# Two independent halves behind a loop: alternating phases replaced by a written order of finer steps

### Which function is being tuned?

```python
x = x + L0_xattn(layernorm(x), ctx_1024)   # 16 heads of 8, softmax over 1601 context rows
x = x + L0_attn(layernorm(x))              # 16 heads, self attention over 64 tokens
x = x + L0_ffn(layernorm(x))               # rotary attention, rmsnorm, shared + 8 routed experts (top 2), rmsnorm
x = x + L1_xattn(ctx_1024, layernorm(x))   # linear attention masked, norm, linear attention to ctx, norm, ffn, norm
x = x + L1_attn(layernorm(x))              # masked self attention
x = x + L1_ffn(layernorm(x))               # quantized linear, conv over 3 tokens, silu, quantized linear
return x
```

### What does the change do?

Each generator gets further yield points, with the value 1, ahead of most of its waits. `phase` runs a generator on to its next `yield 0`, so everything outside the woven part keeps its order. The woven part is no longer built by alternation but by a string for each engine, in which a letter stands for one fine step of half 0 (a) or half 1 (b): 273 letters for TensorE, 263 for ScalarE, 325 for VectorE, 192 for GpSimd. In all strings half 1 has more steps than half 0, since part of half 0 lies in the closing functions. Instructions, buffers and semaphores are the same.

```diff
+        def phase(gen):
+
+            while next(gen, 0):
+                pass
+
+        def weave(first, second):
+
             live = [first, second]
             while live:
                 live = [g for g in live if next(g, "end") != "end"]
 
+        def follow(halves, first, second):
+
+            for half in halves:
+                next(first if half == "a" else second, 0)
+
+        PE_HALVES = (
+            "bbaaabbabbabaabbababaababbbababbaabbababbaaababaaababbababbbaababbabbabaabbbbababbaabababaababababba"
+            "bababaababbbabbbaabbaaabaabbabaababbabababbabaababbabaabababababbababbaabababababbabaabaabbbbaaabbab"
+            "baababbaaabbbbabbaaaabababaaababaabbababaabbabbabaabababaaaaabbbbababaabb"
+        )
...
         def attn_pe(pe, f, c, ready, into, wv, branch):
             masked = c == 2
+            yield 1
             pe.wait_ge(*ready)
...
             for k in range(4):
                 w, c = (W["f0_Win"], W["f0_W1"])[k // 2], k % 2
                 if k == 1:
+                    yield 1
                     pe.wait_ge(*at("m_dve", f, 0, "logits"))
                 if k >= 2:
+                    yield 1
                     pe.wait_ge(*at("m_dve", f, 0, f"hid{k - 2}"))
...
             for c in range(4):
+                yield 1
                 act.wait_ge(*at("b_dve", f, 0, f"conv{c}"))
...
-            weave(second(), first, 0)
+            follow(PE_HALVES, first, second())
...
-            weave(tail_act(act, 1), first, 0)
+            follow(ACT_HALVES, first, tail_act(act, 1))
...
-            weave(tail_dve(dve, 1), first, 0)
+            follow(DVE_HALVES, first, tail_dve(dve, 1))
...
-            weave(tail_pool(pool, 1), first, 0)
+            follow(POOL_HALVES, first, tail_pool(pool, 1))
```

More of the change, by code:

```diff
@@ L189, in own @@
             dve.wait_ge(s["dve_own"], dve_steps[0])
-        def weave(first, second, lag):
-            for _ in range(lag):
-                next(first)
+        def phase(gen):
+            while next(gen, 0):
+                pass
+        def weave(first, second):
             live = [first, second]
@@ L197, in weave @@
                 live = [g for g in live if next(g, "end") != "end"]
+        def follow(halves, first, second):
[6 more added lines that the diff above has]
+        )
+        ACT_HALVES = (
+            "bbbbabbbabbbababaaabbabaaaabbbbaabbaabbaabbabbababababbabbaaabababbaabbbaabaaababbbaabbabbbababbabba"
+            "aababbbaaabbabaabbaaabbaababbabbbabaabaabbabaababaaabbbaabaabbbabbaaababbbabaabbbaababaaabbbaaabbbbb"
+            "bbaaaaaaabababbaabababbabaabbbabaaabbaaaaabbaaabaabbbbabbabaabb"
+        )
+        DVE_HALVES = (
+            "babababbabaabbbabbbbabaaaaabbbabbbabaabbaaaaabaabbaabaabbbbbbbabbbbabbaaabaabbabbbaabaabbaababbababb"
+            "abaababaabaababbbabbbbbabababaaabbaaababbaabbaaabbbaabaabbbaabbabbaaabaabbbaabbaabbbabaaabbbbaabbaaa"
+            "bababbaabaabbbaaabbabbabbabbaaaabbbbaaababaaaabbbabaaabbabbbaaabbaabbaababbbbaaabaaaaaabbbbaabbbaaaa"
+            "aabbbababbabaaababbbbaabb"
+        )
+        POOL_HALVES = (
+            "abaaaaaabbbbbbababbaaaaaaabbaabaabbaabbabbbbbbabbbabbabbabbbaabbbabbbabbbbabaabaaabaabbaababbaabbbaa"
+            "baabbabababbaaaaaabbbabbaababbabbaababaababbabbbaaabbaabababbbaaabbaaaabbabaababbabbabbaabaa"
+        )
         def cent_bank(f, c):
@@ L1536, in closing_pe @@
             pe.wait_ge(s["centre_ready"], 1)
-            next(first)
+            phase(first)
             for i in range(2, 7):
@@ L1619, in _ @@
             norms = [norm_pe(pe, f, 0, xT, x_in) for f in range(2)]
-            next(norms[0])
-            next(norms[1])
+            phase(norms[0])
+            phase(norms[1])
             pe_item(pe, "T", 0, 0, PS[:, 4, :])
             pe_item(pe, "T", 1, 0, PS[:, 5, :])
-            next(norms[0])
+            phase(norms[0])
             pe_item(pe, "K", 0, 0, PS[:, 6, :])
-            next(norms[1])
+            phase(norms[1])
             pe_item(pe, "T", 2, 0, PS[:, 7, :])
-            next(norms[0])
+            phase(norms[0])
             pe_item(pe, "K", 1, 0, PS[:, 4, :])
-            next(norms[1])
+            phase(norms[1])
             pe_item(pe, "T", 3, 0, PS[:, 5, :])
@@ L1759, in _ @@
             pool.wait_ge(s["early_in"], 16)
-            weave(norm_pool(pool, 0, 0), norm_pool(pool, 1, 0), 0)
+            weave(norm_pool(pool, 0, 0), norm_pool(pool, 1, 0))
             pool_keys(pool, 0, 0, 0)
```

### What does the profiler show before the change?

One profiled execution on the slowest core, in us unless ns is written; L12 is line 12 of the kernel. 1 busy time (PEld: TensorE's weight loads), 2 busy tenths in 40 slices (PEclk: granted clock), 3 DMA queues, 4 the chain that ended last, 5 costly groups with the idle time before them and its releaser, 6 DMA issues.

```text
span 958.9 us, 24149 instructions
## 1 busy us (share of the span) xinstructions
PE 852.9 (89%) x10741; PEld 593.8 (62%) x10743; DVE 594.8 (62%) x1117; ACT 433.3 (45%) x599; POOL 296.2 (31%) x317
## 2 busy tenths in 40 slices
PE   8999999999999999999999786878998778978753
PEld 5577667767766776677677464746545567645642
DVE  4866766776677677667766635464586454354576
ACT  3556666565666566565656343204110122213343
POOL 4324523542453255235324234243001000042100
PEclk9999999999999999999999797778899687689865
DMA  8011011001101110110110000000000000000000
GB/s 323 1 37 36 3 36 36 31 7 37 36 1 36 37 36 3 36 36 2 36 36 2 2 1 1 3 1 3 1 0 1 1 1 1 1 1 2 2 1 22
DMA packets 4375, 21.26 MB, mean 22 GB/s; under 512 B 672, under 2 KB 1712, under 8 KB 4144
## 3 DMA queue, kind: packets, MB, share of 16 engines
q1 hardware_dynamic: 4272, 19.72, 5.7%
HBM read 19.19 MB, written 0.52 MB: 21 GB/s over the span
## 4 chain that ended last, share of the span: by engine, by line
PE 72%; DVE 14%; ACT 8%; issue 3%; POOL 2%; another core or an unknown queue 0%; DVEq 0%; ACTq 0%; POOLq 0%
PE PS L358 9%; PE PS L404 9%; PE PS L391 8%; PE PS L413 5%; PE PS L368 5%; PE PS L352 5%; PE PS L225 3%; ACT arena L443 3%; PE PS L386 2%; PE PS L681 2%; PE PS L1022 2%; PE PS L335 2%; PE PS L873 2%; DVE mx L481 2%; PE PS L422 1%
## 5 line engine op out<-in xcount | busy, mean ns | idle before, releaser
L481 DVE TENSOR_REDUCE mx<-PS 128x1 f32<-128x400 f32 (+1 forms) x480 | 252.0, 567 | 107.5 <-PE PS L368 103.6
L443 ACT ACTIVATE arena<-PS 128x2048 f32<-128x2048 f32 (+1 forms) x112 | 196.4, 1754 | 111.3 <-PE PS L391 111.3
L391 PE MATMUL PS<-Qz,kT 32*128 32x256 f32 (+1 forms) x1664 | 121.1, 376 | 0.0
L404 PE MATMUL PS<-arena 128*32 128x192 f32 (+3 forms) x3328 | 114.4, 277 | 0.1
L358 PE MATMUL PS<-early,arena 128*128 128x256 f32 (+1 forms) x416 | 112.6, 396 | 0.0
L404 PEld LDWEIGHTS PS<-arena 128*32 128x32 f32 (+1 forms) x3328 | 82.8, 110 | 41.7 <-issue 25.4
L391 PEld LDWEIGHTS PS<-Qz,kT 32*128 32x128 f32 (+1 forms) x1664 | 95.8, 182 | 1.4
L274 POOL TENSOR_TENSOR rstd<-rstd,vecs 128x4 f32<-128x4 f32 x22 | 22.7, 1038 | 238.3 <-DVE rstd L259 238.3
L368 PE MATMUL PS<-kTb,Qzb 32*128 32x400 bf16 (+1 forms) x480 | 89.8, 334 | 0.9 <-ACT arena L452 0.5
L358 PEld LDWEIGHTS PS<-early,arena 128*128 128x128 f32 (+1 forms) x416 | 69.5, 185 | 16.7 <-DVE mx L481 5.4
L532 POOL TENSOR_TENSOR arena<-arena 128x832 f32<-128x832 f32 (+2 forms) x48 | 56.8, 1183 | 20.6 <-ACT arena L463 18.1
(11 more groups left out here) (294 smaller groups left out, 1303.7 us busy)
## 6 DMA issues: line engine op xcount, KB each, us to landing
arena<-ctx_in SPq DMA_DIRECT2D x16, 768.0 KB
late<-late_in SPq DMA_DIRECT2D x1, 4941.0 KB, 18.3
early<-early_in SPq DMA_DIRECT2D x1, 960.0 KB, 5.2
arena<-ctx_in SPq DMA_DIRECT2D x16, 32.5 KB
out<-arena SPq DMA_DIRECT2D x2, 256.0 KB, 2.0
vecs<-vecs_in SPq DMA_DIRECT2D x1, 35.5 KB, 4.9
```

The source lines that it names most:

```text
L391: mm = pe.matmul(PS[0:r, g, (t % 2) * 256:(t % 2) * 256 + 256], kT[mpar][h, t * P:t * P + r], Qz[mpar][h, :, :], start=False, stop=True, s ...
L404: mm = pe.matmul(PV[32 * g:32 * g + 32, c0:c1], VK[mpar][0:r, t, 40 * g + w0:40 * g + w0 + 32], p[0:r, g, (t % 2) * 256 + c0:(t % 2) * 256 ...
L443: act.activation(PR[(mpar + i) % 2][0:r, :, 0:256 * len(ts)], PS[0:r, 0:4, 0:256 * len(ts)], ACT.Exp).then_inc(s["exp_done"], 1)
L481: dve.tensor_reduce(mx[:, g, pair, chunk:chunk + 1], J[:, 0:c.stop - c.start], AX_X, ALU.max)\
```

### How fast was the old version?

| what | value |
|---|---|
| median of 3 runs | 967.8 us (968.1, 958.81, 967.8) |
| profiled execution | 960.8 us, span 958.9 us |
| busy PE / DVE / ACT / POOL | 852.9 / 594.8 / 433.3 / 296.2 us |
| granted clock of TensorE, mean | 0.911 |

### Faster or slower?

The kernel now needs 2.9% less time.

The changed kernel takes 937.39 us (median of 4 runs, 933.28 to 940.55), before 967.5 us: ratio 0.9707, 95% interval 0.9633 to 0.9781. The profiled execution took 934.31 us, with a span of 932.4 us and a mean granted clock of 0.931 (before: 0.911). One run of a kernel further down (987.94 us, of the kernel with a median of 980.05) was in a slower state of the chip and is left out of that kernel's ratio.

A forecast was written before the change was run, and what follows sets the result against it. Bound behind the loop: TensorE's order plus one half's dependency chain. Gaps 16 us and the end 4 us, less 2 us of new waits, make 18 us off 967.8, about 950 us; range 933 to 966 us.

The forecast's parts named there:

- the gap term: Behind the loop, ahead of the last 39 us: a third of TensorE's 47.5 us of gaps to go, 16 us.
- The gain of 30 us that was named for a higher clock: Outside the experts' stretch: if denser work keeps the granted clock above about 0.76, the gain grows to 30 us.
- the low end: Fast edge of the forecast range for the whole kernel, 933 us, tied to denser work keeping the clock higher.
- 4 at the end: Last 39 us, short steps of the last layer with 22.8 us of TensorE gaps: 4 us won, independent work being short.
- 2 of new waits: Behind the loop: some new waits where the written order does not fit the chip's real durations, a loss of 2 us.
- the waits named: TensorE's waits for GpSimd's norm power step, the linear attention's softmax (6.1 us in one) and the last layer's rounding; many fillable.
- the experts' stretch: From 680 to 720 us, TensorE busy 37.1 of 40 us at full clock: claimed to give nothing.
- near 0.76: Granted clock the prediction gave for the part behind the loop outside the experts' stretch.
- Each engine may turn to the other half: Behind the loop: engines may switch halves at most waits, where before they finished a phase first; the win is gap time.
- The risk named: One piece too early on VectorE or TensorE holds up both halves; five more 2 us stalls, no gap filled: about 978 us.

### Why was the prediction right, and which of its terms were not?

**The main cause.** VectorE and ScalarE, which feed TensorE, now follow orders of their own that turn to the other half inside a phase; TensorE then has fewer gaps, and a higher granted clock. With all four engines on one common written order of whole phases the kernel took 1.0225 of before. With VectorE and ScalarE alone on strings of their own it took 0.9774, with GpSimd as well 0.9708 (938.4 us, interval 0.9677 to 0.9739), as good as the full change (937.39 us, 0.9707). TensorE's own string alone, on top of the common order, gave 1.0121. In the traces TensorE did the same work behind the loop in 277.7 us of busy time in place of 295.4 before the change, and its gaps fell from 83.1 to 73.7 us. Why these strings do it is argued and not shown: an in-order engine that serves two chains holds up one of them whenever it stands in front of a wait of the other, and finer steps allow an order in which this costs less.

**Direction and size.** Forecast were 950 us, in a range of 933 to 966, and faster by over 1% as the likeliest; measured were 937.39 us. Direction and range hold, but the gain is 30 us against the 18 forecast, and it is made up otherwise than forecast: the gap term came out too large and the clock, left out of the sum, outweighed it, so two errors partly cancel. The gain of 30 us that was named for a higher clock fits, but it gives 967.8 - 30 = 938 us and not the 933 of the low end.

**The gap term was too large.** The prediction had 16 us of TensorE's gaps ahead of the end closed, 4 at the end, and 2 of new waits, 18 in all. Behind the loop the gaps fell by 9.5 us in all, from 83.1 to 73.7. At the end nothing was won: in the last 39 us TensorE stood idle for 22.8 us before and for 23.4 after. VectorE is busy for 43.9 of the 51.4 us behind half 1's last norm, where both halves' convolutions now arrive together, and TensorE's wait for the convolution grew from 7.0 to 16.4 us. Of the waits named, that for the rounding steps halved (11.2 to 5.4 us), that for the norm's power step fell a little (11.6 to 9.0), and that for the softmax did not fall (7.6 and 8.2). That the experts' stretch gives nothing held: its 64 largest matmul records took 28.7 us before and 27.6 after.

**The clock was put at the edge, and was the larger part.** The prediction left a rise of the clock out of its sum and named it only for the low end of the range. Its "near 0.76" was what three of the 40 us stretches from 640 us on had (0.75 and 0.76); three had 0.81 to 0.85, and the last 39 us 0.59. The same 2,960 matmul records took 295.4 us before and 277.7 us after, 17.6 us less, at a mean clock behind the loop of 0.79 and 0.83. So about two thirds of the 27.1 us between the traces are the rate of TensorE, one third its gaps. That work in TensorE's waits raises its clock was shown in the old order. With one float32 matmul put ahead of most waits for the power step, the granted clock between 739 and 861 us rose from 0.74 to 0.78 up to 0.86 to 0.92. The kernel took 1.0019 of before (interval 0.9981 to 1.0058), although it had about 15 us more to do, an estimate from 18 matmuls of 0.86 us: some 6 us of it went into gaps and the higher clock paid for about 8. Over the other orders of the same instructions, clock and gaps behind the loop go together: 0.84 with 77.1 us of gaps, 0.73 with 93.2, 0.71 with about 116. The page "TensorE: Matmul & The Clock Gate" of the Trainium skill says in the section "Part 1: The HAM clock gate" that "the default state is throttled, and activity releases the throttle"; the clock that rose with the added matmuls agrees with the second half of that.

**"Each engine may turn to the other half" was too simple.** The prediction took the freedom to switch for the gain. Switching at each new step point in a fixed alternation, with the old pairs of phases, made the kernel 1.0686 of before. Closing the five-phase lead of half 0 and keeping strict alternation gave 0.9968. A written order of whole phases on all engines gave 1.0225. None of these ingredients pays much alone; what paid is an order for each feeding engine that fits the others.

**The risk named was real.** The strongest way to the other side was a piece placed too early on an in-order engine, with 10 us more. Three other orders of the same instructions came out slower than before: by about 12 us (980.05 us, TensorE on its string and the rest on the common order), 22 us (986.26, all on the common order) and 66 us (1030.54, switching at each step point in the old pairs). Which pieces stood too early in them was not traced.

**Open.** VectorE and ScalarE were not separated: with one on its string and the other on the common order they would wait for each other in a circle in the last layer. Nor is it shown what of their part is the order of the phases and what the switches inside them. TensorE's order of phases was the new one wherever the gain appeared, so it may be part of it.

### What carries over to other kernels?

When two chains share in-order engines, write an order for each engine apart, and look first at the engines that feed the busiest one; one common order, however good for the busiest, can be worse than plain alternation. Count what closing TensorE's gaps gives back through its clock as well as the gaps: here it was 17.6 us beside 9.5. A switch point is worth nothing without an order that uses it: here, used in plain alternation, it cost 7%.

### What did the hardware show that was not expected?

Identical instructions in identical order on TensorE took 313.5 us or 278.4 us of busy time behind the loop, depending only on when the other engines delivered. Among them are 128 small matmuls, 256 records: their median was 273 ns where a clock of 0.50 was granted (665.5 to 681.7 us, the level of 1.2 GHz) and 211 ns at 0.93 (654.3 to 664.0 us, nearly all at 2.4 GHz). And some 15 us of extra float32 matmuls in the waits of the kernel before cost no measurable time: about 6 us fell into gaps, and the clock that they kept up paid for most of the rest.
